# The lookup stage of a two-layer kernel on eight cores: flat order of slices, other index transfers, another order on every engine

## The chip, the cores and the metric

The kernel runs on the eight cores of one Trainium2 chip. Two cores share a batch element: both compute its first layer whole, and each gives back half of the tokens of the second. The metric is the time of the slowest core in device microseconds. Times within the kernel are microseconds from the start of the profiled execution.

## The reference

The input is x of 4 x 1024 tokens with 256 features. What matters here is the first layer and in it the feed-forward part, whose weights are not given but looked up in a table of 16 entries (gate and up 688 x 256, down 256 x 688):

```python
xn = _layernorm(x)
x = x + _L0_attn_ref(xn, ...) + _L0_ffn_ref(xn, lut, gate_idx, up_idx, down_idx)

def _ghost_linear(x, idx, lut):
    w = lut[idx]
    return jnp.einsum('bsh,oh->bso', x, w)

def _L0_attn_ref(hidden_states, ...):
    h = layernorm(hidden_states) * ln_g + ln_b
    query, keys, values = lin(h, Wq, bq), lin(h, Wk, bk), lin(h, Wv, bv)
    qw = jnp.exp(lin(query, Wqa, bqa) * scale)
    qw = qw / jnp.cumsum(qw, axis=1)
    pooled_query = jnp.cumsum(qw * query, axis=1)
    mixed_keys = pooled_query * keys
    kw = jnp.exp(lin(mixed_keys, Wka, bka) * scale)
    ...
    return pooled_keys * values
```

The second layer, with softmax attention and a routed feed-forward part, is not touched.

## The kernel before

Every product of float32 numbers is made of three matmuls: each operand is split into a high part and the rest, and high x high, low x high and high x low are added up (`split3`, lines 53 to 55). So each weight and each activation needs a high part, which ACT makes by a copy, and a low part, which is a subtraction of DVE or GpSimd. There is no scheduler: each engine runs a list of instructions written out by hand, in that order, and waits on semaphores.

**The lookup.** The weights of the feed-forward part are laid out flat, 4288 columns of 128 partitions, and made in nine slices of 432 to 512 columns (`LOOKUPS`). For a slice there are four steps (`QUADS`), each for four entries of the table. In a step DVE compares the indices with four entries (`masks`, L726: one instruction on 128 x 4n bf16), and PE multiplies the masks by the table in three bf16 parts (`look_up`, L433: 12 matmuls, each from all 128 partitions to a quarter of the PSUM rows). After four steps ACT copies the high part out (`keep`, L591) and DVE subtracts for the low part (`keep_low`, L732). There are four mask buffers and four PSUM banks: a mask waits until the lookup four steps back is done, a lookup until `keep_low` four slices back is done.

**The indices.** They arrive as int32 in five chunks of one or two slices. For a chunk `load_raw` (L315) issues two DMAs a slice, one for each half of 64 partitions; ACT converts them to bf16 (`convert`, L585); `store_rows` (L320) writes them to DRAM, its destination read as `r (j f) -> j r f` with j = 4 outermost; `load_indices` (L328) reads them back in one DMA, each row copied to four partitions. All DMAs are issued by SP, in one list, and a wait in it holds all behind it. The raw index words, the converted rows, the normalised tokens and the raw weights share memory (`stage`, `spare_sb`, `hid`, `late_rows`).

**What runs between the lookups.** PE transposes the normalised tokens (`turn`, L448; `TURNS` says after which step), makes the part of the biases that comes from ln_b (`bias_of_norm`, L461), projects the queries (`QUERIES`) and the second queries (`SECONDS`). ACT normalises (L612), copies the transposed tokens' high parts (`turned_high`, L617), makes the weights' high parts (`weight_high`, L598 and L600), adds the bias to the queries (L622), copies c_hi (L633) and takes exponentials (L638). DVE makes the low parts (`turned_low` L756, `weight_low` L740 and L743, `split_low` L762). GpSimd has set up constants and is idle until `times`.

**Behind the lookups** PE runs gate and up matmuls (`gate_and_up`) for twelve groups; ACT takes SiLU (`silu_of`, L646), DVE multiplies (`product`, L768) between the scans (`sum_up`, L776; `pool_up`, L798) and reciprocals (L787) of the attention part; GpSimd multiplies (`times` L388, `weighted` L393) and makes hid_lo (L381). The list of DVE there begins:

```python
        for c in range(KD):
            sum_up(0, 0, c)
        reciprocal(0, 0, 0)
        product(0)
        reciprocal(0, 0, 1)
```

Of the kernel before, what the change touches and what calls it, by code (L numbers as in the profile page):

```python
# [26 lines left out]
C0 = 6  # L27
# [52 lines left out]
def build(nc, a, out):  # L80
    with ExitStack() as whole:
# [27 lines left out]

        def load_ahead(sp):  # L110

            qkv, rt, gu = raw["qkv"], raw["rt"], raw["gu"]
            sp.dma_start(qkv[:], a["w_qkv"].rearrange("(k p) o -> p k o", p=P)).then_inc(raw_in["qkv"], 16)
            sp.dma_start(rt[:], a["router"].rearrange("(k p) o -> p k o", p=P)).then_inc(raw_in["qkv"], 16)
# [7 lines left out]
        idx_rows = [nc.dram_tensor(f"idx_rows{c}", [QUARTER, 4 * n], BF16) for c, n in enumerate(CHUNK_COLS)]  # L122
        with ExitStack() as layer0:
            run_layer0(nc, a, idx_rows, raw["qkv"], layer0, sem, x_sb, order, ident, mean, var, rstd, shift, (stats, pair), eps_col, routing,
                       region, load_ahead)
# [45 lines left out]
CHUNKS = [(0,), (1, 2), (3, 4), (5, 6), (7, 8)]  # L171
# [23 lines left out]
def run_layer0(nc, a, idx_rows, spare_sb, scope, sem, x_sb, order, ident, mean, var, rstd, shift, stat_raw, eps_col, routing, region,  # L195
               load_ahead):
# [6 lines left out]
    def indices(c):  # L203
# [55 lines left out]
    def acc(j):  # L259
# [3 lines left out]
             "mask_used kept x_rows stat_step root normed x_turned x_hi x_lo bias_ps bias w_hi w_lo proj_ps "  # L263
# [3 lines left out]
     mask_ok, mask_used, kept, x_rows, stat_step, root, normed, x_turned, x_hi_ok, x_lo_ok, bias_ps, bias_ok,  # L267
# [1713 lines left out]
```

## Time and profile before

| | us |
|---|---|
| median of 3 runs | 388.81 (388.53 to 389.16) |
| profiled execution, own time | 381.68 |
| its span, slowest core (core 5) | 379.7 |
| spans of the eight cores | 376.2 to 379.7 |
| lookup stage, first to last lookup | 18.3 to 78.4 |
| end of layer 0 | about 167.5 |

The span runs from the first to the last instruction of a core. Busy shares of the whole span are PE 83%, DVE 67%, ACT 50%, GpSimd 33%; they are averages over stages with different limits.

### The profile page before, as it was taken

How to read it: one execution, taken by the hardware profiler on the slowest of the kernel's cores; microseconds unless marked ns; L12 is line 12 of the kernel's file. 1: busy time of each engine (PE TensorE's matmuls, PEld its weight loads, DVE VectorE, ACT ScalarE, POOL GpSimd, SP SyncE). 2: the span in 40 equal slices, each digit the busy share in tenths (PEclk: the TensorE clock that was granted, in tenths of full speed). 3: DMA queues.
4: the chain of work that ended last, by engine and by line, in shares of the span. 5: the costliest groups of instructions: out<-in, count | busy, mean ns of one | idle time of the engine just before them, and what ended most of it. 6: DMA issues, size and time to landing. Idle time of an engine off the chain costs nothing.

```text
span 379.7 us, 5454 instructions; the slowest of 8 cores (376.2 to 379.7 us)
## 1 busy us (share of the span) xinstructions
PE 317.0 (83%) x1979; PEld 199.3 (52%) x1979; DVE 252.9 (67%) x400; ACT 188.1 (50%) x335; POOL 126.5 (33%) x128
## 2 busy tenths in 40 slices
PE   0078969796998997958994989989899999998975
PEld 0043735464776786856973867777523323322224
DVE  3567735889979599373579576777698888850004
ACT  2295742331344511437574424424477777787671
POOL 8400000038626453406975658646301001010000
PEclk9998988899699898996989899999999999999999
DMA  4976281059000000007059992000000000000001
GB/s 87 254 195 185 52 237 58 2 148 293 24 0 0 2 1 3 0 9 210 0 180 195 176 183 45 0 2 0 1 2 1 3 0 4 0 1 3 0 0 57
DMA packets 21608, 24.79 MB, mean 65 GB/s; under 512 B 3774, under 2 KB 18766, under 8 KB 21582
## 3 DMA queue, kind: packets, MB, share of 16 engines
q1 hardware_dynamic: 21582, 24.44, 26.5%
q8 instruction: 16, 0.26, 0.3%
q14 instruction: 10, 0.08, 0.1%
HBM read 20.41 MB, written 3.98 MB: 64 GB/s over the span
## 4 chain that ended last, share of the span: by engine, by line
PE 37%; DVE 7%; ACT 4%; POOL 4%; issue 2%; DMA 1%; ACTq 0%; DVEq 0%; POOLq 0%
PE ps L1432 8%; PE ps L1414 7%; PE ps L1422 5%; PE ps L1344 2%; PE ps L53 2%; PE ps L54 2%; PE ps L55 2%; POOL k_stack L1272 2%; PE ps L1389 2%; PE ps L1393 2%; PE ps L1391 2%; ACT parts L1608 2%; ACT parts L1624 1%; DVE half_max L1727 1%; DVE equal L1764 1%
## 5 line engine op out<-in xcount | busy, mean ns | idle before, releaser
L1608 ACT ACTIVATE parts<-ps 128x512 f32<-128x512 f32 x128 | 65.8, 600 | 23.2 <-PE ps L1414 23.2
L1817 DVE TENSOR_REDUCE half_max<-ps 128x1 f32<-128x512 f32 x90 | 56.0, 682 | 8.2 <-PE ps L1422 8.0
L433 PE MATMUL ps<-mask,table 128*32 128x464 bf16 (+2 forms) x432 | 30.7, 441 | 26.4 <-DVE mask L726 26.3
L1414 PE MATMUL ps<-q_stack,k_stack 99*128 99x512 bf16 x128 | 45.3, 382 | 4.6 <-ACT parts L1608 3.2
L388 POOL TENSOR_TENSOR stage<-stage 128x512 f32<-128x512 f32 x8 | 14.7, 1856 | 72.1 <-DVE stage L776 72.1
L433 PEld LDWEIGHTS ps<-mask,table 128*32 128x32 bf16 x432 | 11.9, 111 | 42.3 <-issue 24.8
L1432 PE MATMUL ps<-parts,v_sb 128*32 128x512 f32 x256 | 34.1, 605 | 0.1
L1727 DVE TENSOR_REDUCE half_max<-ps 128x1 f32<-128x512 f32 x38 | 26.1, 687 | 12.1 <-PE ps L1344 12.1
L1422 PE MATMUL ps<-k_stack,q_stack 96*128 96x512 bf16 x90 | 33.7, 380 | 0.4 <-DVE half_max L1817 0.4
L1414 PEld LDWEIGHTS ps<-q_stack,k_stack 99*128 99x128 bf16 x128 | 11.7, 97 | 39.2 <-ACT parts L1608 24.7
L53 PE MATMUL ps<-xt_hi,gu_hi 128*128 128x512 f32 (+2 forms) x56 | 27.8, 496 | 2.7 <-DVE qkv L1748 2.7
L787 DVE RECIPROCAL stage<-stage 128x512 f32<-128x512 f32 x8 | 26.7, 3342 | 0.0
L726 DVE TENSOR_SCALAR mask<-region,entry 128x1856 bf16<-128x1856 bf16 (+2 forms) x36 | 23.7, 710 | 4.3 <-PE ps L433 2.5
L53 PE MATMUL ps<-xt_hi,f_hi 128*116 128x512 f32 (+1 forms) x48 | 20.3, 424 | 4.5 <-DVE hid L768 4.5
L381 POOL TENSOR_TENSOR hid_lo<-hid,hid_hi 116x512 fp32r<-116x512 f32 (+1 forms) x12 | 16.3, 1361 | 21.4 <-ACT hid_hi L652 21.4
L54 PE MATMUL ps<-xt_hi,gu_lo 128*128 128x512 f32 (+2 forms) x56 | 22.1, 395 | 0.0
L1254 POOL TENSOR_TENSOR m_parts<-neg_max,zeros 128x16 bf16<-128x16 f32 x4 | 0.9, 220 | 63.6 <-DVE neg_max L1813 63.6
L55 PE MATMUL ps<-xt_lo,gu_hi 128*128 128x512 f32 (+2 forms) x56 | 22.0, 393 | 0.0
L1235 POOL TENSOR_TENSOR hid_parts<-qkv,hid_parts 128x512 fp32r<-128x512 f32 (+1 forms) x13 | 17.2, 1321 | 13.3 <-ACT hid_parts L1601 13.3
L1824 DVE RECIPROCAL inv<-ps 128x16 f32<-128x16 f32 x4 | 1.0, 258 | 30.9 <-PE ps L1441 30.9
L54 PE MATMUL ps<-xt_hi,f_lo 128*116 128x512 f32 (+1 forms) x48 | 20.0, 417 | 0.0
L55 PE MATMUL ps<-xt_lo,f_hi 128*116 128x512 f32 (+1 forms) x48 | 19.8, 414 | 0.0
(239 smaller groups left out, 775.3 us busy)
## 6 DMA issues: line engine op xcount, KB each, us to landing
k_stack<-k_parts SPq DMA_DIRECT2D x24, 128.0 KB, 5.0
region<-idx_rows SPq DMA_DIRECT2D x2, 976.0 KB, 8.4
k_parts<-parts SPq DMA_DIRECT2D x4, 384.0 KB, 2.6
q_stack<-q_parts SPq DMA_DIRECT2D x24, 64.0 KB, 5.0
region<-in_gate_w SPq DMA_DIRECT2D x2, 704.0 KB, 8.9
region<-in_up_w SPq DMA_DIRECT2D x2, 704.0 KB, 7.1
dn<-in_down_w SPq DMA_DIRECT2D x1, 1408.0 KB, 9.4
x_sb<-in_x SPq DMA_DIRECT2D x2, 512.0 KB, 6.2
```

The lines of the kernel that those rows point to most:

```text
L53: pe.matmul(out, w_hi, x_hi, start=first, stop=False, skip_group_check=True)
L54: pe.matmul(out, w_lo, x_hi, start=False, stop=False, skip_group_check=True)
L55: return pe.matmul(out, w_hi, x_lo, start=False, stop=last, skip_group_check=True)
L433: ins = pe.matmul(ps[j * QUARTER:(j + 1) * QUARTER, i % LOOK_BANKS, 0:cols], table[:, r, quad, :], mask[:, n % MASKS, j, 0:cols], start=(q ...
L726: dve.tensor_scalar(mask[:, m % MASKS, :, 0:n], indices(c)[:, :, lo:lo + n], entry[:, quad:quad + 1], None, ALU.is_equal).then_inc(mask_ok, 1)
L787: dve.reciprocal(sums[:, u, :], sums[:, u, :]).then_inc(recip_ok, 1)
L1414: pe.matmul(ps[:, n % 3, :], k_stack[hg][0:ROWS + PART, j, s * P:(s + 1) * P], q_stack[hg][0:ROWS + PART, j, :], start=True, stop=True).th ...
L1422: pe.matmul(ps[:, max_bank(g, u), :], q_stack[g][0:ROWS, j, qt * P:(qt + 1) * P], k_stack[g][0:ROWS, j, kh * BLK:(kh + 1) * BLK], start=Tr ...
L1432: ins = pe.matmul(o_ps[32 * j:32 * j + VW, :], v_sb[:, s, h, :], probs[:, s % 2, j, :], start=(s == 0), stop=(s == KT - 1))
L1608: act.activation(probs[:, s % 2, j, :], ps[:, (HG * t + j) % 3, :], ACT.Exp, scale=1.0 / HD ** 0.5).then_inc(exp_ok, 1)
L1727: dve.tensor_reduce(half_max[:, u // HU, u % HU:u % HU + 1], misc, AX.X, ALU.max, negate=True).then_inc(first_reduced, 1)
L1817: dve.tensor_reduce(half_max[:, g % 2, u:u + 1], ps[:, max_bank(g, u), :], AX.X, ALU.max, negate=True).then_inc(reduced, 1)
```

## The change

The nine slices come in flat order: six of gate and up, then three of down. The indices come in six chunks. A raw chunk is one DMA: both halves of the indices side by side on 64 partitions, the even chunks on the lower 64, the odd ones on the upper 64; the rows are stored as they stand and read back in two DMAs. ACT therefore converts twice the columns on half the partitions. The raw k, ka and v weights move to where the second layer's qkv weights will lie; ACT scales them there in place, GpSimd makes their low parts, and the second layer's qkv load waits for that. The lists of all engines are reordered. In a step the PSUM quarters are written in the order 0, 2, 1, 3.

```diff
-LOOKUPS = []
-for _c in range(C0):
-    LOOKUPS.append((4 * sum(F0C[:_c]), 4 * F0C[_c]))
-    if _c % 2:
-        LOOKUPS.append((GU0 + (_c - 1) * D, 2 * D))
+LOOKUPS = [(4 * sum(F0C[:c]), 4 * F0C[c]) for c in range(C0)] + [(GU0 + c * D, 2 * D) for c in range(0, C0, 2)]
-CHUNKS = [(0,), (1, 2), (3, 4), (5, 6), (7, 8)]
+CHUNKS = [(0,), (1, 2), (3, 4), (5, 6), (7,), (8,)]
...
-    TURNS = {(0, 3): [(0, 0), (0, 1), (0, 2), (0, 3)], (2, 1): [(1, 0)], (2, 2): [(1, 1)], (2, 3): [(1, 2), (1, 3)]}
-    QUERIES = {(2, 3): [0, 1, 2, 3]}
-    SECONDS = {(3, 1): [0], (3, 3): [1], (4, 3): [2, 3]}
+    TURNS = {(0, 3): [(0, 0), (0, 1), (0, 2), (0, 3)], (1, 1): [(1, 0)], (1, 3): [(1, 1)], (2, 1): [(1, 2)],
+             (2, 3): [(1, 3)]}
+    QUERIES = {(3, 1): [0, 1], (3, 3): [2, 3]}
+    SECONDS = {(4, 1): [0, 1], (5, 1): [2], (5, 3): [3]}
...
         def load_raw(c):
...
-            for i in CHUNKS[c]:
...
-                for h in range(2):
-                    sp.dma_start(raw_idx[c][halves[h], at:at + n], a["idx"][0:HALF_P, h, lo:lo + n]
-                                 ).then_inc(raw_idx_in[c % 2], 16)
+            sp.dma_start(raw_idx[c].rearrange("p (h f) -> p h f", h=2), a["idx"][0:HALF_P, :, lo:lo + CHUNK_COLS[c]]
+                         ).then_inc(raw_idx_in[c % 2], 16)
...
-            sp.dma_start(idx_rows[c].ap().rearrange("r (j f) -> j r f", j=4), row_idx[c]).then_inc(row_idx_out[c % 2], 16)
+            sp.dma_start(idx_rows[c].ap(), row_idx[c]).then_inc(row_idx_out[c % 2], 16)
...
-            copies = idx_rows[c].ap().rearrange("r (e f) -> r e f", e=1).broadcast_to([QUARTER, 4, 4 * CHUNK_COLS[c]])
-            sp.dma_start(indices(c).rearrange("p j f -> p (j f)"), copies).then_inc(idx_in[c % 2], 16)
+            for q in range(2):
+                rows = idx_rows[c].ap()[q * QUARTER:(q + 1) * QUARTER, :]
+                copies = rows.rearrange("r (e f) -> r e f", e=1).broadcast_to([QUARTER, 4, n])
+                sp.dma_start(indices(c).rearrange("p j f -> p (j f)")[:, q * n:(q + 1) * n], copies
+                             ).then_inc(idx_in[c % 2], 16)
...
         load_raw(0)
         load_raw(1)
+        for t, name in ((lut, "lut"), (entry, "entry")):
...
         store_rows(0)
...
         load_indices(0)
         store_rows(1)
         load_raw(2)
+        load_indices(1)
+        load_raw(3)
+        store_rows(2)
         sp.dma_start(ln_g[:], a["ln_g"]).then_inc(w_first_in, 16)
         sp.dma_start(ln_b[:], a["ln_b"]).then_inc(w_first_in, 16)
         load_weights(("q", "qa"), w_first_in)
-        load_indices(1)
-        store_rows(2)
-        load_raw(3)
+        load_indices(2)
         load_raw(4)
-        load_indices(2)
         store_rows(3)
+        load_raw(5)
         store_rows(4)
+        load_indices(3)
+        store_rows(5)
+        load_indices(4)
+        load_indices(5)
         load_weights(("k", "ka", "v"), w_in)
-        load_indices(3)
-        load_indices(4)
...
         load_ahead(sp)
+        sp.wait_ge(w_lo_ok, 5)
+        load_ahead_qkv(sp)
```

On GpSimd, ahead of `times(0, 0)`:

```diff
+        for n, w in enumerate((WK, WKA, WV)):
+            pool.wait_ge(w_hi_ok, n + 3)
+            pool.tensor_tensor(w_lo[:, w, :, :], w_raw[w], w_hi[:, w, :, :], ALU.subtract).then_inc(w_lo_ok, 1)
```

On PE, `bias_of_norm(WQ)` waits for all low parts of the tokens (`x_lo_ok`, 4 * KD) and comes after step (2, 3); those of WK and WV move from behind step (6, 1) to behind the last lookup, ahead of `gate_and_up(0)`. On ACT:

```diff
-            if w in (WQ, WK, WV):
+            if w in (WK, WV):
+                act.wait_ge(bias_ps, 3 * KD)
+                for k in range(KD):
+                    act.activation(w_raw[w][:, k, :], w_raw[w][:, k, :], ACT.Copy, scale=ln_g[:, k:k + 1]
+                                   ).then_inc(w_scaled, 1)
+                act.wait_ge(w_scaled, (2 if w == WV else 1) * KD)
+                ins = act.activation(w_hi[:, w, :, :], w_raw[w], ACT.Copy)
...
         normalise(0)
+        keep(0)
         convert(2)
-        keep(0)
-        for t in range(2 * KD - 1):
+        for t in range(2 * KD):
             turned_high(0, t)
+        normalise(1)
+        convert(3)
+        keep(1)
+        for t in range(KD):
+            turned_high(1, t)
+        keep(2)
+        for t in range(KD, 2 * KD):
+            turned_high(1, t)
         weight_high(WQ)
         act.wait_ge(w_first_in, 6 * 16)
         weight_high(WQA)
...
+        convert(4)
+        convert(5)
         act.wait_ge(bias_ok, 2)
         for c in range(KD):
             query(0, c)
             split_high(0, 0, c)
-        convert(4)
+        keep(3)
         for c in range(KD):
             query(1, c)
-        keep(3)
         for c in range(KD):
             exponential(0, 0, c)
-        for c in range(KD):
             split_high(0, 1, c)
         keep(4)
+        keep(5)
         for c in range(KD):
             exponential(0, 1, c)
-        keep(5)
+        keep(6)
+        keep(7)
+        keep(8)
         act.wait_ge(w_in, 6 * 16)
         weight_high(WK)
         weight_high(WKA)
         weight_high(WV)
-        keep(6)
-        keep(7)
-        keep(8)
         silu_of(0)
```

And on DVE, where `weight_low` of the three late weights is gone and the two scans `sum_up(0, 0, c)` are taken from behind `keep_low(8)` to ahead of slice 7's masks, the new list from behind `keep_low(0)` on is, with its loops written out short:

```
turned_low(0, 0 to 3)
masks(1, 0 to 3)      masks(2, 0 and 1)    turned_low(1, 0 and 1)   keep_low(1)
masks(2, 2 and 3)     turned_low(1, 2 and 3)   keep_low(2)
masks(3, 0 and 1)     bias_of(WQ)  weight_low(WQ)  bias_of(WQA)  weight_low(WQA)
masks(3, 2 and 3)     masks(4, 0 and 1)    split_low(0, 0, both)    keep_low(3)
masks(4, 2 and 3)     masks(5, 0)          split_low(0, 1, both)    keep_low(4)
masks(5, 1 to 3)      masks(6, 0 and 1)    keep_low(5)              masks(6, 2 and 3)
sum_up(0, 0, both)
masks(7, 0 and 1)     keep_low(6)          masks(7, 2 and 3)
masks(8, 0 and 1)     keep_low(7)          masks(8, 2 and 3)        keep_low(8)
bias_of(WK)  bias_of(WKA)  bias_of(WV)     reciprocal(0, 0, 0)      product(0)
```

## Rows read from the trace of the kernel before

**Rows 1.** The page's first line.

```profile
span 379.7 us, 5454 instructions; the slowest of 8 cores (376.2 to 379.7 us)
```

**Rows 2.** Stretches of core 5: busy us of PE, PEld, DVE, ACT, POOL, clock, DMA.

```profile
4.00:6.00 2.00, 0.00 (x0) 0.00 (x0) 1.12 (x2) 0.00 (x0) 1.93 (x4) 1.00 0.81 172
...
14.00:16.00 2.00, 0.00 (x0) 0.00 (x0) 2.00 (x7) 0.00 (x0) 0.00 (x0) 1.00 0.96 245
...
17.00:80.00 63.00, 51.99 (x543) 29.07 (x544) 41.25 (x78) 33.43 (x60) 0.00 (x0) 0.89 0.45 118
...
42.00:44.00 2.00, 2.00 (x10) 1.59 (x9) 1.31 (x3) 1.97 (x4) 0.00 (x0) 1.00 0.29 96
...
72.00:74.00 2.00, 2.00 (x28) 0.84 (x24) 2.00 (x5) 0.00 (x0) 0.00 (x0) 0.50 0.03 8
```

**Rows 3.** Waits of PE from 17 to 80 us: total, times, longest.

```profile
PE ps L433 <- DVE mask L726: 26.3, 5, 18.3
```

**Rows 4.** Timeline of SP: start, duration, line, transfer, count.

```profile
1.81 3.70 SPq L315 DMA_DIRECT2D stage<-in_idx  x6
...
6.91 0.67 SPq L320 DMA_DIRECT2D idx_rows<-qkv  x1
...
11.02 0.61 SPq L328 DMA_DIRECT2D region<-idx_rows  x1
...
38.94 5.84 SPq L320 DMA_DIRECT2D idx_rows<-late_rows  x2
```

**Rows 5.** Timeline of PE; in brackets the idle time before and its releaser.

```profile
18.29 4.83 PE L433 MATMUL ps<-mask,table 128*32 128x464 bf16 x48 [18.29 <-DVE mask L726]
...
38.91 0.48 PE L53 MATMUL ps<-xt_hi,w_hi 128*128 128x512 f32 x1
...
44.74 1.38 PE L433 MATMUL ps<-mask,table 128*32 128x464 bf16 x24
...
55.26 2.51 PE L433 MATMUL ps<-mask,table 128*32 128x464 bf16 x24 [3.36 <-DVE mask L726]
...
65.92 1.95 PE L461 MATMUL ps<-ln_b,stage 128*128 128x1 f32 x16
...
71.09 5.25 PE L433 MATMUL ps<-mask,table 128*32 128x432 bf16 x72 [1.93 <-DVE mask L726]
...
78.42 0.49 PE L53 MATMUL ps<-xt_hi,f_hi 128*116 128x512 f32 x1
```

**Rows 6.** Timeline of DVE.

```profile
28.99 3.87 DVE L726 TENSOR_SCALAR mask<-region,entry 128x1856 bf16<-128x1856 bf16 x6
...
52.76 1.29 DVE L762 TENSOR_TENSOR c_lo<-stage,c_hi 128x512 fp32r<-128x512 f32 x2 [5.00 <-ACT c_hi L633]
...
79.85 1.21 DVE L776 TENSOR_TENSOR_SCAN stage<-one,stage 128x512 f32<-128x512 f32 x1
...
82.50 3.35 DVE L787 RECIPROCAL stage<-stage 128x512 f32<-128x512 f32 x1
...
85.77 0.63 DVE L768 TENSOR_TENSOR hid<-hid,ps 116x512 f32<-116x512 f32 x1
```

**Rows 7.** Timeline of ACT.

```profile
22.84 0.96 ACT L585 ACTIVATE qkv<-stage 128x928 bf16<-128x928 int32 x1
...
28.18 2.06 ACT L612 ACTIVATE stage<-x_sb,shift,rstd 128x256 f32<-128x256 f32 x4
...
67.07 0.91 ACT L598 ACTIVATE w_hi<-stage,ln_g 128x256 fp32r<-128x256 f32 x2 [1.61 <-PE ps L461]
...
79.16 1.28 ACT L646 ACT_TABLE_LOAD   x1
...
80.45 0.60 ACT L646 ACTIVATE hid<-ps 116x512 f32<-116x512 f32 x1
```

**Rows 8.** Timeline of GpSimd.

```profile
81.24 3.48 POOL L388 TENSOR_TENSOR stage<-stage 128x512 f32<-128x512 f32 x2 [67.30 <-DVE stage L776]
...
87.24 1.29 POOL L381 TENSOR_TENSOR hid_lo<-hid,hid_hi 116x512 fp32r<-116x512 f32 x1
```

More of the change, by code:

```diff
@@ L431, in look_up @@
             for r in range(PART):
-                for j in range(4):
-                    ins = pe.matmul(ps[j * QUARTER:(j + 1) * QUARTER, i % LOOK_BANKS, 0:cols], table[:, r, quad, :],
-                                    mask[:, n % MASKS, j, 0:cols], start=(quad == 0 and r == 0),
+                for q, h in ((0, 0), (0, 1), (1, 0), (1, 1)):
+                    rows = slice((2 * h + q) * QUARTER, (2 * h + q + 1) * QUARTER)
+                    ins = pe.matmul(ps[rows, i % LOOK_BANKS, 0:cols], table[:, r, quad, :],
+                                    mask[:, n % MASKS, 2 * q + h, 0:cols], start=(quad == 0 and r == 0),
                                     stop=(quad == QUADS - 1 and r == PART - 1), skip_group_check=True)
@@ L856, in _ @@
         keep_low(0)
-        for t in range(2 * KD - 1):
+        for t in range(2 * KD):
             turned_low(0, t)
+        dve.wait_ge(*indices_arrived(1))
+        masks(1, range(QUADS))
+        masks(2, (0, 1))
+        for t in range(KD):
+            turned_low(1, t)
+        keep_low(1)
+        masks(2, (2, 3))
+        for t in range(KD, 2 * KD):
+            turned_low(1, t)
+        keep_low(2)
+        dve.wait_ge(*indices_arrived(2))
+        masks(3, (0, 1))
         dve.wait_ge(w_first_in, 6 * 16)
@@ L863, in _ @@
         weight_low(WQA)
[L864 to L872 removed]
+        masks(3, (2, 3))
+        masks(4, (0, 1))
         for c in range(KD):
             split_low(0, 0, c)
[L875 to L879 removed]
         keep_low(3)
@@ L882, in _ @@
         dve.wait_ge(*indices_arrived(3))
-        masks(5, (0, 1))
+        masks(5, (0,))
+        for c in range(KD):
+            split_low(0, 1, c)
         keep_low(4)
-        masks(5, (2, 3))
+        masks(5, (1, 2, 3))
         masks(6, (0, 1))
@@ L888, in _ @@
         masks(6, (2, 3))
-        dve.wait_ge(w_in, 6 * 16)
-        bias_of(WK)
-        weight_low(WK)
-        bias_of(WKA)
-        weight_low(WKA)
-        bias_of(WV)
-        weight_low(WV)
+        for c in range(KD):
+            sum_up(0, 0, c)
         dve.wait_ge(*indices_arrived(4))
@@ L902, in _ @@
         masks(8, (2, 3))
-        dve.wait_ge(constants, 2)
         keep_low(8)
-        for c in range(KD):
-            sum_up(0, 0, c)
+        dve.wait_ge(w_in, 6 * 16)
+        for w in (WK, WKA, WV):
+            bias_of(w)
         reciprocal(0, 0, 0)
```

108 lines of the change are left out of this document (48 added, 60 removed).

## The prediction

> **What bounds the kernel now.** I read the page first, then the stretches of the front of the kernel, then the waits and the engines' timelines there. The span is 379.7 us [rows 1], and the change touches only what runs before about 80 us. From 17 to 80 us no engine is full: of 63 us PE is busy 52, DVE 41, ACT 33, GpSimd 0 [rows 2]. So no engine's total sets this stage, but who waits for whom. PE waits for masks 26.3 us, 18.3 of it ahead of the first lookup [rows 3]. The circle is: masks (DVE), lookup (PE), keep (ACT), keep_low (DVE), next masks; whatever stands between two of these in an engine's fixed order is paid by all.
>
> A lookup step is 12 matmuls. 24 of them take 1.38 us with a tail of the last at full rate, 2.51 us at half rate [rows 5]: 0.66 or 1.2 us a step. At 72 to 74 us the granted clock is 0.50 [rows 2], the level of 1.2 GHz; PE had stood idle 1.93 us just before [rows 5]. A mask costs DVE 0.64 us (six in 3.87 [rows 6]).
>
> I call T the end of the last lookup, 78.42 us [rows 5]. Behind it DVE runs two scans (79.85 to 82.50, 2.65 us), a reciprocal of 3.35, and the first product at 85.77, that is T+7.35 [rows 6]. DVE then has nearly no gap for 25 us, and PE, ACT and GpSimd hang on its order, so I carry a shift of the first product to the end one for one.
>
> **The start.** Before, lut, entry and six raw-index loads are issued ahead of store_rows(0), the loads from 1.81 to 5.51; from the first of them to the store at 6.91 it is 5.1 us [rows 4]. Now raw chunk 0 is issued first, at about 0.8, in one DMA. Its convert covers 928 columns on 64 partitions instead of 464 on 128. ACT pays by columns, 0.96 us for 928 [rows 7], so chunk 0 costs about 0.4 more: 0.8 + 5.1 + 0.4 = 6.3. The store and the x loads behind it leave 0.6 us earlier. From that store to the index load at 11.02 it is 4.1 us for 116 KB [rows 4]. The old store walked four quarters in its outermost dimension; while a later one of them (issued from 38.94 on [rows 4]) ran alone, 42 to 44 us, the DMA engines were busy 0.29 of the time, against 0.96 in the x loads [rows 2]. Now it is 64 plain rows. I take 1.2 us off store and x together (bounds 0 and 2.1, half of the 4.1). The start gains 1.8 us, range 0.6 to 2.7. The lut's chain moves back, but only the first matmul at 18.29 needs it, and DVE is free ahead of x.
>
> The share of 0.29 is near four engines of sixteen. The Trainium skill, page DMA: Bandwidth & Descriptors, section on why a DMA increments its semaphore by 16 and not by 1, says that a DMA runs on the largest number of engines up to 16 that divides the slowest dimension of both its sides; by it the old store has four and the new one sixteen, and the gain would stand near the upper bound.
>
> **Slices 0 to 2.** First lookup 16.5, its four steps end 21.3 (4.83 us at half rate [rows 5]). Now keep(0) is ahead of convert(2), which has 1856 columns: at most twice 0.96, I take 1.7. Four high parts of about 0.53 end at 25.8, DVE's low parts at 26.4, and there the masks of slice 1 start, before at 28.99 [rows 6]. Chunk 1's indices no longer stand behind six weight loads. ACT: normalise(1), 4.0 us (half of it is in [rows 7]), to 29.8; convert(3) to 31.5; keep(1), two high parts to 33.5. DVE: two low parts, keep_low(1), masks(2, 2 and 3) to 36.3. PE ends slice 2 at 37.2. keep(2), two high parts and their low parts end at 39.5.
>
> **Queries.** bias_of_norm(WQ) now waits for all eight low parts and runs 39.5 to 40.5; WQ's high part 41.6, its low part 42.4. Before, the first query matmul ran at 38.91 [rows 5]: a new wait of 3.5 us, covered in part by two steps of slice 3 that go ahead. 24 matmuls, four queries, take 5.8 us (38.91 to 44.74 [rows 5]), a pair 2.8 with its lead. Two queries, two steps, two queries end at 49.4. Before, the same stood there by about 48.8 (44.74, four steps, a second query of 1.4). Here the change is behind. Then two steps and two second queries to 53.5, two steps to 54.8; slice 4 ended at 57.7 before (55.26 + 2.51 [rows 5]). This gain comes from c_hi: DVE stood 5.0 us behind it [rows 6] with keep_low(3) and masks(4) queued behind, and PE lost 3.36 us [rows 5]. Now masks(4) and masks(5, 0) are ahead of split_low(0, 1).
>
> Converts 4 and 5 (1024 columns, 1.05 us each) run 42.2 to 44.2, behind WQ's and WQA's high parts. SP waits in store_rows(4) for the first; load_indices(3), store 5, index loads 4 and 5 and the late weights queue behind it. Chunk 3's load leaves at 43.9; PE needs its mask at 54.6 and stands until then on other work, so 9 us of cover for a load of 944 KB. The late weights leave at about 51 to 54 and are wanted at T.
>
> **To the last lookup.** PE waits 2 us ahead of step (5, 1), whose mask is behind split_low and keep_low(4). With two second queries and slice 6 it is at 65.0. DVE runs two scans (2.65) ahead of masks(7), so PE waits 2 us again, as it waited 1.93 for the weights' low parts (2.3 us of DVE that are gone). Six steps took 5.25 us there, in part at half rate [rows 5]; I charge the same. T = 74.7, 3.7 us earlier, 1.9 of it from the order.
>
> **Behind T.** PE runs the 16 bias matmuls, 1.95 us [rows 5], which lay before slice 7. ACT can begin only when both biases are made, since it scales w_raw in place: WK 0.91 [rows 7] and a copy of 0.6, WKA 0.5, WV 1.5, to T+5.6; table load 1.28 and SiLU 0.60 [rows 7], T+7.5. DVE, rid of the scans, has its reciprocal done at T+5.8 and waits 1.7. The product starts at T+7.5 for T+7.35: the scans' 2.65 us are paid back. GpSimd's three subtractions, 1.29 each by its nearest row [rows 8], follow ACT to T+7.5; WK's is there at T+4.9 and PE's projection comes at T+7.5. Two multiplications (3.48 as a pair [rows 8], 2.6 at best) and weighted(0, 0) end at T+11.4 to T+12.3; DVE wants it at T+14. Cover 2 us; each us of delay beyond it would be lost whole.
>
> **At no cost:** the order of PSUM quarters in a step (as many matmuls); twelve index loads for five (0.55 us of SP each, in its idle time); wide slices last; keep(5) ahead of the second exponentials (their scans come after T); the qkv load behind w_lo (no reader in this layer; without the cover it would cost some 5 us).
>
> Sum: -1.8 (start) -1.9 (order) +0.1 (behind T) = -3.6 us, on the profiled execution's 381.7 (its span and 2.0 around it). The median is 388.8, 7.1 above it; no row says where these lie, so the change goes over unscaled: **385.2**.
>
> **Rivals.**
> A, as above: 0.40.
> B, the 2 us gap in slice 5 drops PE to half rate, as 1.93 us did: two steps at most +1.1, a second query +1.3 for 1.4 at full rate, 0.7 covered. 386.9: 0.20.
> C, the start gives nothing. A raw load now is one piece of up to 464 KB into 64 partitions. Raw loads ran at 172 GB/s at 4 to 6 us, x at 245 [rows 2]; if large pieces hold the queue, 1.8 is lost: 387.0: 0.12. The Trainium skill, page SBUF — State Buffer, section Door 1 (the DMA port swizzle), says 64 partitions reach half the ports: 196 GB/s at 1 MiB where 128 get 328. By it the two first raw loads, 696 KB, take 3.6 us as an estimate, and this rival is that rule.
> D, more: slice 7 at full rate (0.7), start 2.7 (0.9 more), less half rate behind T (up to 2): 383: 0.08.
> E, no change: T moves less than 1 us, or GpSimd's multiplications come 3 us later than here: 388.8: 0.07.
> F, slower. From 37 to 62 us PE works in short pieces, with waits at 37.8, 40.5 and 41.8. If the clock stays at half there, each us of full-rate work costs one more. The stretch holds 17.8 us of it (10 steps, 8 queries). From 3.6 us doubled the change gains nothing; with a third, 5.8, it ends at 391.0: 0.13. Against it: from 38.9 to 51.9 PE ran this mixture at full rate.
>
> A measurement of this kernel tells 0.2%, 0.8 us, from no change. Faster: A to D less their edges, 0.77; same 0.09; slower 0.14. 382.0 to 389.0 leaves out F and the edges of the rest; A alone is 383.8 to 386.6.
>
> **What would show it.** First lookup 16.5; masks of slice 1 at 26.4; first query 42.4; T 74.7; the product at T+7.5 behind ACT's scaling; DVE never behind an index DMA. A first lookup after 17.7 is C; a clock of 0.5 in most of 40 to 55 us is F. I am wrong if DVE waits for chunk 3, or if the product comes after T+9.

## The result, and the profile after

| | us |
|---|---|
| predicted | 385.2 (382.0 to 389.0) |
| changed kernel, median of 4 runs | 391.07 (389.75 to 391.21) |
| kernel before, median of 4 runs | 388.67 (383.04 to 389.16) |
| ratio of the undisturbed runs | 1.021 (1.015 to 1.027) |
| the same two kernels in another series, 10 and 26 runs | 383.67 and 381.44, ratio 1.0045 (1.0020 to 1.0069) |

The change is slower: by the medians of this series 2.4 us or 0.6%. The ratio of 1.021 sets the changed kernel against the one run of before at 383.04, since the comparison drops its other three. Why both kernels have a time near 382 and one near 390 is the main finding below. The counts of pairs of cores below leave out every pair in which a core took over 391.5 us.

The page after, and the cores: span and mean granted clock.

```profile
span 389.0 us, 5454 instructions; the slowest of 8 cores (381.8 to 389.0 us)
```

```profile
core 0: 386.9 us, clock 0.889
core 1: 389.0 us, clock 0.891
...
core 6: 381.8 us, clock 0.951
core 7: 381.9 us, clock 0.955
```

Before, all eight stood at 0.946 to 0.959, and the span was 379.7 [rows 1]. Here are stretches of core 1 before (first fence) and after (second), with the same columns as [rows 2].

```profile
83.00:87.00 4.00, 4.00 (x19) 3.15 (x18) 4.00 (x3) 1.08 (x2) 2.54 (x2) 1.00 1.08 299
...
100.00:140.00 40.00, 36.83 (x180) 29.87 (x180) 32.10 (x28) 15.95 (x22) 19.34 (x13) 0.96 0.00 1
180.00:230.00 50.00, 44.34 (x235) 35.46 (x235) 34.97 (x63) 23.98 (x43) 36.39 (x32) 0.93 0.82 148
250.00:370.00 120.00, 111.01 (x636) 44.53 (x635) 73.59 (x124) 79.80 (x152) 12.75 (x28) 0.99 0.00 1
```

```profile
83.00:87.00 4.00, 4.00 (x18) 3.15 (x17) 2.06 (x3) 3.68 (x7) 4.00 (x4) 0.91 0.97 271
88.00:92.00 4.00, 4.00 (x17) 3.20 (x16) 4.00 (x2) 0.60 (x1) 4.00 (x4) 0.81 0.99 280
100.00:140.00 40.00, 38.39 (x171) 32.06 (x170) 30.31 (x29) 16.71 (x23) 17.52 (x12) 0.76 0.00 1
180.00:230.00 50.00, 46.45 (x219) 39.09 (x218) 30.49 (x55) 24.66 (x42) 33.72 (x30) 0.74 0.62 140
250.00:370.00 120.00, 113.41 (x642) 49.35 (x644) 81.24 (x133) 76.42 (x148) 21.42 (x36) 1.00 0.00 1
```

The granted clock has a third level, 0.81, beside 1.00 and 0.50. It comes at about 85 us, 7 us behind the last lookup, returns after every fall to 0.50, and is gone by 250 us, though TensorE stays 95% busy. Cores 6 and 7 don't have it.

The timelines of core 1 that answer to [rows 4] to [rows 8]. SP:

```profile
0.81 1.32 SPq L320 DMA_DIRECT2D stage<-in_idx  x2
...
5.57 0.52 SPq L325 DMA_DIRECT2D idx_rows<-qkv  x1
...
8.20 1.22 SPq L336 DMA_DIRECT2D region<-idx_rows  x2
```

DVE (the first mask; slice 1; the reciprocal, product, reciprocal, scans, and second product behind the lookups):

```profile
18.74 0.70 DVE L753 TENSOR_SCALAR mask<-region,entry 128x1856 bf16<-128x1856 bf16 x1 [1.09 <-DMA region<-idx_rows]
...
29.52 3.76 DVE L753 TENSOR_SCALAR mask<-region,entry 128x1856 bf16<-128x1856 bf16 x6
...
80.80 3.34 DVE L816 RECIPROCAL stage<-stage 128x512 f32<-128x512 f32 x1
86.08 0.69 DVE L795 TENSOR_TENSOR hid<-hid,ps 116x512 f32<-116x512 f32 x1 [1.94 <-ACT hid L674]
86.69 3.35 DVE L816 RECIPROCAL stage<-stage 128x512 f32<-128x512 f32 x1
89.95 4.38 DVE L805 TENSOR_TENSOR_SCAN stage<-one,carry,stage 128x512 f32<-128x512 f32 x2
94.25 2.21 DVE L827 TENSOR_TENSOR_SCAN stage<-one,stage 128x512 f32<-128x512 f32 x1
96.39 0.65 DVE L795 TENSOR_TENSOR hid<-hid,ps 116x512 f32<-116x512 f32 x1
```

GpSimd behind the lookups:

```profile
82.31 3.80 POOL L416 TENSOR_TENSOR w_lo<-qkv,w_hi 128x512 fp32r<-128x512 f32 x3 [68.53 <-ACT w_hi L622]
86.07 2.53 POOL L406 TENSOR_TENSOR stage<-stage 128x512 f32<-128x512 f32 x2
88.55 1.29 POOL L411 TENSOR_TENSOR stage<-stage 128x512 f32<-128x512 f32 x1
89.80 1.29 POOL L399 TENSOR_TENSOR hid_lo<-hid,hid_hi 116x512 fp32r<-116x512 f32 x1
91.04 2.21 POOL L411 TENSOR_TENSOR stage<-stage 128x512 f32<-128x512 f32 x1
```

The last lookup ends at 78.6 on this core. The product comes 7.5 us later and waits 1.94 us for ACT. The index load is issued at 8.20 for 11.02, yet the first mask is no earlier.

One core misleads, so here are the medians over the eight cores of one profiled execution each, in us. "0.81" says in how many pairs of cores (0 and 1, 2 and 3, ...) this level lasted up to about 240 us. "To layer 1" ends at the second layer's first instruction on ACT. Each column from the second to the fifth is a length from the point before it.

| | first lookup | to last lookup's end | to product 0 | to product 1 | to layer 1 | layer 1 starts | 0.81 |
|---|---|---|---|---|---|---|---|
| before | 18.9 | 58.0 | 7.3 | 9.2 | 71.0 | 164.6 | 0 |
| changed, first series | 18.7 | 59.2 | 7.5 | 10.3 | 74.8 | 170.2 | 3 |
| changed, second series (r1) | 18.7 | 58.6 | 7.5 | 10.3 | 72.6 | 167.4 | 0 |
| e1 old transfers | 17.5 | 56.7 | 7.5 | 10.3 | 72.6 | 164.9 | 0 |
| e2 DVE's low parts | 18.3 | 61.3 | 7.7 | 9.9 | 71.0 | 168.5 | 0 |
| e4 old query order | 19.1 | 61.9 | 7.5 | 10.3 | 72.6 | 171.0 | 0 |
| e9 late weights at the old place | 18.4 | 60.9 | 7.2 | 9.2 | 72.5 | 169.2 | 1 |
| e11 rest | 18.2 | 58.9 | 7.5 | 9.3 | 71.0 | 166.3 | 0 |
| e16 old transfers and rest | 17.4 | 57.8 | 7.5 | 9.3 | 71.0 | 163.8 | 0 |

### The profile page after: what moved, and what is told of

Its sections match the earlier page's. It is cut to its first block, busy times and chain, and to the rows that moved or that the text cites. A ratio compares the mean times of both kernels' runs of the same rounds, so it can differ in the third digit from the quotient of the medians.

```text
span 389.0 us, 5454 instructions; the slowest of 8 cores (381.8 to 389.0 us)
## 1 busy us (share of the span) xinstructions
PE 329.5 (85%) x1979; PEld 210.9 (54%) x1979; DVE 252.6 (65%) x395; ACT 193.4 (50%) x338; POOL 128.7 (33%) x131
## 4 chain that ended last, share of the span: by engine, by line
PE 44%; DVE 7%; ACT 3%; issue 1%; DMA 1%; ACTq 0%
PE ps L1458 8%; PE ps L1440 7%; PE ps L1448 5%; PE ps L53 4%; PE ps L54 3%; PE ps L55 3%; PE ps L1370 2%; PE ps L1415 2%; PE ps L1417 2%; PE ps L1419 2%; ACT parts L1634 2%; DVE half_max L1753 1%; PE ps L1323 1%; PE ps L1467 1%; PE ps L1401 1%
## 5 line engine op out<-in xcount | busy, mean ns | idle before, releaser
L456 PE MATMUL ps<-mask,table 128*32 128x464 bf16 (+2 forms) x432 | 28.3, 408 | 29.5 <-DVE mask L753 29.5
L456 PEld LDWEIGHTS ps<-mask,table 128*32 128x32 bf16 x432 | 10.3, 103 | 44.4 <-issue 23.8
L53 PE MATMUL ps<-xt_hi,gu_hi 128*128 128x512 f32 (+2 forms) x56 | 30.1, 538 | 0.4 <-DVE qkv L1774 0.4
L416 POOL TENSOR_TENSOR w_lo<-qkv,w_hi 128x512 fp32r<-128x512 f32 x3 | 3.8, 1290 | 68.5 <-ACT w_hi L622 68.5
L53 PE MATMUL ps<-xt_hi,f_hi 128*116 128x512 f32 (+1 forms) x48 | 21.5, 447 | 3.0 <-DVE hid L795 3.0
L54 PE MATMUL ps<-xt_hi,gu_lo 128*128 128x512 f32 (+2 forms) x56 | 23.7, 423 | 0.0
L55 PE MATMUL ps<-xt_lo,gu_hi 128*128 128x512 f32 (+2 forms) x56 | 23.6, 421 | 0.0
L55 PE MATMUL ps<-xt_lo,f_hi 128*116 128x512 f32 (+1 forms) x48 | 21.3, 444 | 0.0
L54 PE MATMUL ps<-xt_hi,f_lo 128*116 128x512 f32 (+1 forms) x48 | 21.3, 443 | 0.0
```

Source lines behind the costliest of these rows:

```text
L53: pe.matmul(out, w_hi, x_hi, start=first, stop=False, skip_group_check=True)
L54: pe.matmul(out, w_lo, x_hi, start=False, stop=False, skip_group_check=True)
L55: return pe.matmul(out, w_hi, x_lo, start=False, stop=last, skip_group_check=True)
L456: ins = pe.matmul(ps[rows, i % LOOK_BANKS, 0:cols], table[:, r, quad, :], mask[:, n % MASKS, 2 * q + h, 0:cols], start=(quad == 0 and r == 0),
```

## The experiments

Kernels of one series ran on the same chip, beside the kernel before; e1, e2, e4 with r1; e5 to e8; e9 to e11 with r3; e12 to e15; e16 and e17.

**r1, the changed kernel again.**

> The changed kernel as it stands, beside runs of the kernel before on the same chip. Theory 1 (the order costs): on cores with a mean granted clock near 0.95 it takes about 382 us where the kernel before takes 376 to 377, and the 5 us lie before the end of layer 0 (about 169.5 for 164.6). Theory 2 (the clock alone costs): where the clock is equal the two take the same within 1 us, and only cores at 0.89 are longer. Both say that a core at 0.89 is about 6 us longer than one at 0.95.

Measured 383.67, 1.0045 (1.0020 to 1.0069). In r1's profile 0.81 shows on all cores from 86 to 89 us on, but only until the clock falls to 0.50 at 92 to 98 us; then it is back at 1.00, but for 0.7 to 2.7 us of 0.81 on four cores at about 100 and 3 us on two at 187. What is left is the change's own loss: +2.8 us at the start of the second layer, between the 5 us of the one theory and the 1 us of the other.

**e1, the old index transfers.** Raw loads of 128 partitions, one index load a chunk, four quarters a store; the new order stays.

```diff
-            sp.dma_start(raw_idx[c].rearrange("p (h f) -> p h f", h=2), a["idx"][0:HALF_P, :, lo:lo + CHUNK_COLS[c]]
-                         ).then_inc(raw_idx_in[c % 2], 16)
+                for h in range(2):
+                    sp.dma_start(raw_idx[c][halves[h], at:at + n], a["idx"][0:HALF_P, h, lo:lo + n]
+                                 ).then_inc(raw_idx_in[c % 2], 16)
...
-            sp.dma_start(idx_rows[c].ap(), row_idx[c]).then_inc(row_idx_out[c % 2], 16)
+            sp.dma_start(idx_rows[c].ap().rearrange("r (j f) -> j r f", j=4), row_idx[c]).then_inc(row_idx_out[c % 2], 16)
```

> The changed kernel with the index transfers of the kernel before: raw loads of 128 partitions in two DMAs a slice, 128-partition converts, stores with four outermost quarters, one index load a chunk; order of engines and six chunks stay. If the 64-partition form costs: ACT busy 3.6 us less, slice 1's masks 0.8 us and the first query about 1.5 us earlier against the first lookup, last lookup 1 to 2 us earlier. If the form helps the start: the first lookup is 0.5 to 1.8 us later than in the changed kernel and the last lookup with it. If neither, within 0.5 us.

Measured 381.17, 0.9997 (0.9970 to 1.0024). The first lookup comes 1.2 us earlier and the last 3.0 us earlier than in r1. Other profiles of these two front ends lie closer together: with the old transfers e12, e13 and e16 have 58.1, 57.8 and 57.8 us from first to last lookup for e1's 56.7, and their last lookup ends at 75.8, 75.2 and 75.5; with the new ones the first series, r3, e11 and e15 have 58.9 to 59.2 and 77.6 to 78.2. So the new transfers cost 2 to 3 us. Of these ACT's converts are to be seen: 0.98 + 1.75 + 1.74 + 1.77 + 1.04 + 1.05 = 8.3 us in the changed kernel, 4.8 in this one. In e1 the last lookup ends 2.6 us ahead of the kernel before, and nothing of it reaches the second layer.

**e2, DVE makes the late low parts.**

```diff
-            pool.tensor_tensor(w_lo[:, w, :, :], w_raw[w], w_hi[:, w, :, :], ALU.subtract).then_inc(w_lo_ok, 1)
+            dve.tensor_tensor(w_lo[:, w, :, :], w_raw[w], w_hi[:, w, :, :], ALU.subtract).then_inc(w_lo_ok, 1)
```

> The changed kernel, but DVE makes the low parts of the three late weights, between its first reciprocal and the second, where it waits 1.9 us for the SiLU; GpSimd makes none. If GpSimd's multiplications come late and share a port with DVE's scans: they start 3.8 us earlier, the two scans before the second product take 3.3 us instead of 4.4, first to second product 9.2 to 9.9 us instead of 10.3 although DVE does 0.7 more there; end of layer 0 is 0 to 1 us earlier. Rival, GpSimd is not on the path: first to second product 11.0, all of layer 0 0.7 us later.

Measured 384.5, 1.0076 (1.0047 to 1.0105). GpSimd's multiplications no longer stand behind the low parts and begin while DVE makes masks. DVE, then GpSimd of core 1:

```profile
68.80 3.17 DVE L749 TENSOR_SCALAR mask<-region,entry 128x2048 bf16<-128x2048 bf16 x2
```

```profile
67.54 3.88 POOL L406 TENSOR_TENSOR stage<-stage 128x512 f32<-128x512 f32 x2 [53.75 <-DVE stage L801]
```

In the changed kernel the same pair of masks takes 1.41 us:

```profile
70.80 1.41 DVE L753 TENSOR_SCALAR mask<-region,entry 128x2048 bf16<-128x2048 bf16 x2
```

Here it takes 3.17 and ends only after GpSimd's second multiplication does, at 71.42. TensorE waits for it, and the stage is 2.7 us longer. The Trainium skill, page SBUF — State Buffer, section on the two separate sides, says that DVE and GpSimd share one port pair as an exclusive lock, which the one that starts first holds for its whole instruction; of DVE's instructions it names those in a two-port mode and those with two inputs in SBUF. The trace agrees, here (3.17 us for 1.41) and in e15 (4.38 us for 3.34). e5, with GpSimd held back, has the stage at 58.9 us again.

**e4, the old places of turns and queries.** `TURNS`, `QUERIES`, `SECONDS` and the lists of ACT, DVE and SP around them as before, the rest as changed.

```diff
-    QUERIES = {(3, 1): [0, 1], (3, 3): [2, 3]}
-    SECONDS = {(4, 1): [0, 1], (5, 1): [2], (5, 3): [3]}
+    QUERIES = {(2, 3): [0, 1, 2, 3]}
+    SECONDS = {(3, 1): [0], (3, 3): [1], (4, 3): [2, 3]}
```

> The changed kernel with the order of the kernel before up to slice 5 on all engines and SP (q weights loaded early, bias of WQ behind two of the first transposes, queries behind slice 2, second queries behind slices 3 and 4); new index transfers, flat slices, and everything from slice 6 on stay. If the late queries cost: first query about 20.5 us behind the first lookup instead of 26, last lookup 57 us or less behind the first instead of 59 to 60, so layer 0 ends 2 to 3 us earlier than in the changed kernel. If the order of the queries costs nothing, within 0.5 us of the changed kernel.

Measured 384.8, 1.0065 (1.0045 to 1.0084). From first to last lookup it takes 61.9 us for 58.6: with the new transfers the new order is worth 3.3 us in that stage, and the expectation of 57 us or less fell.

**e5, e6, e7: GpSimd held back until the lookups are done; with the old transfers; with SiLU first.**

```diff
+        wait(pool, kept_lo, NL)
         times(0, 0)
```

> The changed kernel, but DVE makes the three late low parts (in the gap ahead of the first product) and GpSimd's multiplications times(0, 0) and times(0, 1) wait until keep_low(8) is done, so that they no longer run beside the masks of slices 7 and 8. Theory (DVE and GpSimd get in each other's way): a pair of masks takes 1.4 us again, the last lookup ends at 77.5 us as in the changed kernel and not at 79.5 as in the run with DVE's low parts alone, the multiplications are done before DVE's next scans, so the first product to the second takes 9.2 to 9.9 us for 10.3, and the second layer begins near 71.0 us behind the second product for 72.6: it starts near 166, and the time is 0.3 to 0.5% below the changed kernel, no more than 0.1% above the kernel before. Rival (the loss behind the first product hangs on the projections' or the weights' order, not on GpSimd): 10.3 and 72.6 stay, time as the changed kernel's.

> The same, and the index transfers, converts and index layout as before the change (all of the change but its two lossy parts: new order of slices, chunks and engines). Theory: the gains and the losses add up by stage: last lookup at 74.6 us, first product 7.7 us behind it, 9.2 to 9.9 to the second, 71.0 to the second layer at 163, 1.5 us ahead of the kernel before: 0.3 to 0.5% faster than it. Rival (what is won in the lookup stage is lost again whatever GpSimd does): the second layer starts at 165 as in the run with the old transfers alone, time the same as before.

> The same, and ACT takes the first SiLU (with its table load) ahead of the three late weights' high parts; DVE makes the late low parts behind the first product. Theory (the first product waits for ACT only): it comes when the reciprocal is done, about 5.9 us behind the last lookup for 7.7, and the keys' projection is still in time at about 8; another 1.5 us, so 0.7 to 0.9% faster than before. Rival (the keys' projection becomes the wait, since their weights come 1.9 us later): the second product does not move, and the time is that of the run without this edit.

Measured 389.68 (1.0219), 387.72 (1.0159) and 388.61 (1.0177), beside 381.74 for the kernel before: 7.5 us worse than expected in e5 and e6 and 10 in e7. The stage went as expected (e5: 58.9 us for e2's 61.3; e6: last lookup at 75.1), though the first product came at 8.3 and not at 7.7. But the level 0.81 lasted in 8 of 16, 14 of 22 and 13 of 24 undisturbed pairs of cores, and in none of 64 of the kernel before. In e6's profile the two pairs without it start the second layer's work 71.0 to 72.6 us behind the second product, those with it after 74.1, and their second layer takes 216 to 217.6 us for 211 to 213. In e7 the second product did not come earlier than in e6 (19.0 us behind the last lookup for 18.2), as its rival said.

**e8, GpSimd's part alone in the kernel before.**

```diff
+        for n, w in enumerate((WK, WKA, WV)):
+            pool.wait_ge(w_hi_ok, n + 3)
+            pool.tensor_tensor(w_lo[:, w, :, :], w_raw[:, w, :, :], w_hi[:, w, :, :], ALU.subtract).then_inc(w_lo_ok, 1)
```

> The kernel before with one part of the change: ACT scales the late weights in place and GpSimd makes their three low parts, at the place in ACT's list where the kernel before has them (ahead of keep(6)); the scans wait for the last of them. Theory (GpSimd beside DVE's masks slows both): the masks of slice 7 that run beside a subtraction take twice their 0.7 us each, ACT holds keep(6) about 2 us longer, and the 2.3 us that DVE no longer spends there are given back: the last lookup moves by less than 1 us, the time by less than 0.3% either way. Rival (DVE's relief counts whole): the last lookup comes 1.9 us earlier and the time is 0.5% lower.

Measured 383.13, 1.0037 (1.0011 to 1.0063); no pair at 0.81. GpSimd's part brings no gain by itself. Its second layer starts at 166.4 us for 164.6: 7 of its 8 cores have one more fall of the clock to 0.50 at 142 to 146 us, and it starts 72.5 us behind the second product for 71.0.

**r3, e9, e10, e11: what brings 0.81.** e9 and e10 put the k, ka and v weights' work back ahead of the last slices, e10 with the old index transfers too; e11 gives TensorE a rest:

```diff
         gate_and_up(0)
+        pe.wait_ge(hid_ok, 1)
         for g in range(1, 2 * C0):
```

> The changed kernel again, beside the next three. In its profiles TensorE's granted clock fell to 0.81 a few us behind the last lookup: for some 10 us in one series (the time was then 0.45% above the kernel before), up to 240 us in pairs of cores in another (2.1%). Either may come; what counts is what the next three do on the same chip.

> The changed kernel with the k, ka and v weights' work at its old place on every engine: biases on TensorE behind step (6, 1), high parts on ACT ahead of keep(6), low parts on DVE ahead of masks(7), scans behind keep_low(8), and nothing of it on GpSimd. Theory (0.81 comes because ACT, DVE, GpSimd and TensorE work at once behind the last lookup): the level 0.81 is gone or rarer, the second product comes 9.2 us behind the first and the second layer 71.0 behind that; the last lookup comes some 2 us later than in the changed kernel (79.5), so the time without any 0.81 would be 0.3% above before. Rival (0.81 comes from the lookups' order, wide slices last, or from the higher share of busy TensorE in the lookup stage): it stays, with its cost of 4 to 8 us where it lasts.

> The same with the old index transfers too: of the change only the order of slices and of the lookup stage's other work is left. Theory: last lookup at 76.5 to 77, as before; no 0.81; time within 0.3% of before. Rival (the order alone brings 0.81): 0.81 behind the last lookup.

> The changed kernel, but TensorE waits behind gate_and_up(0) until the first product is made, some 3.5 us of rest where it otherwise works without a pause for 17 us. Theory (the level hangs on TensorE's unbroken work behind the last lookup): 0.81 does not come, the clock is at 0.50 for some us after the rest instead, and the second product moves by less than 1 us, since TensorE waits 3.5 us for it anyway. Rival (it hangs on what went before, or on the other engines): 0.81 comes all the same, and the rest costs 1 to 3 us on top.

| | median | undisturbed pairs with lasting 0.81 |
|---|---|---|
| before | 382.08 | 0 of 98 |
| r3 | 390.4 | 16 of 24 |
| e9 | 384.72 | 3 of 43 |
| e10 | 381.34 | 5 of 39 |
| e11 | 387.18 (380.41 to 390.64) | 6 of 44 |

Both ways make the level rarer, neither wholly; the expectations of e10 and e11 that it would not come fell. In e11 every one of the six is the pair 6 and 7; its five runs without it have 380.4 to 383.0, and against these alone its ratio is 1.000 (0.996 to 1.004). In the changed kernel the level hangs on the work that was moved behind the last lookup and on TensorE working on without a rest there. It is not the only way to it: on the chip of e12 to e15 the kernel before, with that work at its old place, has it too.

**e12 to e15.**

```diff
-        hidden_low(0)
         weighted(0, 1)
+        hidden_low(0)
```

is e15's edit; e12 is e1 with the rest, e13 is e1 again, and e14 is the kernel before with the rest.

> The changed kernel with the index transfers, converts and layout as before, and with the rest of TensorE behind gate_and_up(0) until the first product is made. Theory (losses add up: 3 us of transfers, the level 0.81, GpSimd's part): last lookup at 74.6, first product 7.5 later, second 9.3 later, second layer 71.0 later, at 162.5 for 164.6 in the kernel before: 2 us or 0.5% faster, where no pair shows 0.81. Rival (the time won ahead brings 0.81 back, rest or not): pairs at a mean clock of 0.89, time 1 to 2% above before.

> The run with the old transfers again, without the rest, on this chip. Theory: as in its first series but for the level: where the chip holds 0.81 up to 240 us, 386 to 389 us, otherwise 381. Rival (0.81 came from the new transfers): no 0.81 here.

> The kernel before with the same rest of TensorE behind gate_and_up(0). Theory (the rest only helps by keeping the level 0.81 away, and before has none): within 0.2%. Rival (rest and half clock behind it help or harm by themselves, through the later stages): the second layer begins over 0.8 us earlier or later.

> The changed kernel with one swap on GpSimd: hid_lo of the first group behind weighted(0, 1), so that GpSimd is idle when DVE's two scans behind the second reciprocal begin. Theory (a DVE instruction that needs the shared path waits for the end of GpSimd's): the two scans take 3.4 us for 4.4, and the second product comes 9.3 us behind the first for 10.3. Rival (they contend by share of time, whoever is first): 4.4 and 10.3 stay.

| | median | undisturbed pairs with lasting 0.81 |
|---|---|---|
| before | 388.69 | 52 of 90 |
| e12 | 386.54 of six; 379.5 of the three in which no core took over 391.5 us (378.93 to 379.57) | 1 of 20 |
| e13 | 387.88 | 35 of 40 |
| e14 | 382.9 | 0 of 16 |
| e15 | 390.24 | 40 of 44 |

On this chip the kernel before has the level too, and its time is that of the first series. My theory for e14 (no effect) fell: with the rest no pair has it, and the kernel before gets faster: 1.5% by the medians of all runs, ratio 0.9815 (0.9770 to 0.9861) against the nine of its 23 runs that the comparison keeps. e12 against the same nine is 0.973 (0.969 to 0.977), by the medians 379.5 for 388.69, or 2.4%; e13, without the rest, 0.9952 (0.9932 to 0.9973). e12's figure rests on three runs: its other three took 393.5, 395.4 and 409.2 us, each with a pair of cores far behind the rest, and why is not known. e16 below is the same kernel in twelve runs without one like them. The expectation of 386 to 389 us for e13 held. Stretches of e13's core 0, then of e12's core 1:

```profile
83.00:87.00 4.00, 4.00 (x17) 3.31 (x16) 3.00 (x2) 2.08 (x4) 4.00 (x4) 0.82 0.96 259
...
100.00:140.00 40.00, 38.39 (x181) 32.59 (x180) 31.62 (x27) 17.33 (x24) 17.95 (x13) 0.81 0.00 1
180.00:230.00 50.00, 46.40 (x223) 38.92 (x221) 33.07 (x59) 25.46 (x43) 33.00 (x30) 0.77 0.71 134
```

```profile
83.00:87.00 4.00, 3.35 (x8) 2.53 (x9) 4.00 (x3) 0.40 (x1) 3.58 (x3) 0.50 1.01 307
88.00:92.00 4.00, 4.00 (x16) 3.17 (x15) 4.00 (x2) 0.00 (x0) 4.00 (x3) 0.85 0.71 235
100.00:140.00 40.00, 36.07 (x184) 29.09 (x182) 33.36 (x29) 15.21 (x21) 21.37 (x14) 1.00 0.00 1
180.00:230.00 50.00, 44.50 (x241) 35.64 (x240) 36.03 (x64) 24.05 (x44) 36.44 (x32) 0.97 0.67 148
```

The rest itself in e12, on TensorE's timeline: 3.47 us without work, the clock then at 0.50 until 89 us, and full speed behind it. In e14 the rest is longer, 5.0 us.

```profile
83.66 0.77 PE L53 MATMUL ps<-xt_hi,f_hi 128*116 128x512 f32 x1 [3.47 <-DVE hid L795]
```

e15 settles the other loss. DVE, then GpSimd of its core 4:

```profile
84.09 3.35 DVE L816 RECIPROCAL stage<-stage 128x512 f32<-128x512 f32 x1
87.35 3.34 DVE L805 TENSOR_TENSOR_SCAN stage<-one,carry,stage 128x512 f32<-128x512 f32 x2
```

```profile
85.98 1.30 POOL L411 TENSOR_TENSOR stage<-stage 128x512 f32<-128x512 f32 x1
87.58 2.03 POOL L411 TENSOR_TENSOR stage<-stage 128x512 f32<-128x512 f32 x1 [0.31 <-DVE stage L816]
```

GpSimd is idle when the scans begin, and they take 3.34 us; in the changed kernel it is 0.15 us into hid_lo, and they take 4.38. Product 1 comes 9.3 us behind product 0 on all eight cores. So here the one that starts first delays the other until its instruction ends. e11, e12 and e16 show the same between the cores of one execution: where hid_lo starts 0.14 to 0.23 us ahead of the scan the second product comes 10.3 us behind the first (two cores of eight in each), where it starts 1.0 us behind it 9.3 (six of eight).

**e16, e17.** e17 is the kernel of e12 with ACT's order changed:

```diff
+        silu_of(0)
         act.wait_ge(w_in, 6 * 16)
         weight_high(WK)
         weight_high(WKA)
         weight_high(WV)
-        silu_of(0)
```

> The run with the old transfers and the rest once more. Theory: 379 to 380 us on any chip; where the kernel before has no pair at 0.89 (381 to 382 us) that is 0.5% faster, where it has them 2.5%.

> The same, and ACT takes the first SiLU ahead of the late weights' high parts, so that the first product comes 6 us behind the last lookup for 7.5 and TensorE rests 1.5 us less. Theory (a short rest is not enough): pairs at 0.89 come back, time above the run without this edit, unless the chip shows none. Rival (any rest will do, and ACT is what the first product waits for): no 0.89, and the second product 0 to 1.5 us earlier.

Measured 379.82, 0.9946 (0.9920 to 0.9973), and 382.24, 1.0010 (0.9984 to 1.0035); this chip shows the lasting level in no kernel (0 of 92 pairs before). So e12's kernel gains 0.5% on it, and not by the lasting level: against e1, the same kernel without the rest, the second product is 9.3 us behind the first for 10.3, and the second layer 71.0 behind that for 72.6. The rest makes hid_lo start behind the scan on six of eight cores, and these six are also those without the additional fall to 0.50 described below. In e17 TensorE rests 1.4 us and 0.81 is back for a while: on all eight cores, from 86 to 90 us on and for 6 to 15 us, where e16 has it there on two. On core 2, the rest and a stretch behind it:

```profile
81.94 0.49 PE L53 MATMUL ps<-xt_hi,f_hi 128*116 128x512 f32 x1 [1.39 <-DVE hid L795]
```

```profile
88.00:92.00 4.00, 3.10 (x12) 2.06 (x10) 1.65 (x2) 0.00 (x0) 4.00 (x4) 0.81 1.06 355
```

The first product is 2.0 us earlier, the second 2.4 us further behind it, and the second layer 2.5 us further behind that. Which of this is the shorter rest and which the later low parts isn't told apart.

## Why the prediction was wrong

**Where it held.** The lengths within the changed lookup stage: from the first lookup to slice 1's masks 9.9 us forecast and 9.9 on core 1, 9.6 in r1; to the first query 25.9 and 26.1; to the end of the last 58.2 and 58.6; to the product 7.5 and 7.5, behind ACT's scaling. DVE never waited for chunk 3. The 58.2 is in part luck: in r1 slice 6 ended 50.0 us behind the first lookup for 48.5 forecast, and the last steps, charged in part at half rate, ran at full rate. So the failure lies in what these lengths were set against and in what came behind.

**The start, -1.8 forecast, -0.2 measured.** The first lookup comes at 18.7 (median) and not at 16.5. Issuing went better than forecast: the store at 5.57 for 6.3, the index load at 8.20 for 11.02 [rows 4]. But from its issue to the first mask it took 10.5 us, before 6.4 (11.02 to 17.44). By the medians of the eight cores the index load was issued 3.3 us earlier than before (7.9 for 11.2), yet its data landed at 17.5 for 17.8, and x at 14.9 for 15.2. From 10 to 16 us the DMA engines of core 1 were busy 0.93 of the time or more: with the queue this full, an earlier issue did not bring the data earlier. That is rival C's result (0.12). e1 says how much was form: its index load is issued at 10.3, 2.4 us later than in the changed kernel, and lands at 16.5, 1.0 us earlier, and the first lookup is 1.2 us earlier. How that divides between 64 partitions and the split of the index load in two was not tried. Rival E's first condition came true as well: T moved by less than 1 us (77.8 and, in r1, 77.5 for 77.1 by the medians).

**The order, -1.9 forecast, +0.6 measured.** The forecast length of the changed stage was right; the length of the old one was not. I took 18.3 to 78.4, that is 60.1 us, from the one core of the page [rows 5]. It is an outlier: it alone had its clock fall both at 54 to 61 and at 71 to 74 us; the median of the eight is 58.0. The new order does gain (3.3 us in e4, 1.3 between before and e1, less by e12, e13 and e16), and the new transfers take 1 to 2 us of it back within the stage.

**The rest of the layer, carried one for one.** It was not. The step "Cover 2 us" for GpSimd looked only at when weighted(0, 0) is wanted. That held, but GpSimd's multiplications begin 4.5 us and its hid_lo 2.2 us later against the first product than before ([rows 8], [rows 6]), and that put hid_lo into DVE's scans: +1.1 us, shown by e15 and between the cores of e11, e12 and e16. Another 1.6 us came from one more fall to 0.50, some 50 us behind the second product, in 7 of 8 cores of r1 and 1 of 8 before. In both kernels TensorE has the same gap of 2.27 us there, and only in one does the clock fall. In e11, e12 and e16 the two cores with this fall are the two on which hid_lo got ahead of the scan; but in e8 seven of eight have it without that. What decides it isn't settled.

**The sum on a chip without lasting 0.81.** -0.2 + 0.6 + 0.2 + 1.1 + 1.6 = +3.3 by the medians of the parts, +2.8 at the start of the second layer, +2.2 in the time; -3.6 was forecast.

**The level 0.81 was in no rival.** F feared the half clock in slices 3 to 5. It did come there, on all eight cores of r1 from 42 to 46 us on, for 3.4 us on seven of them; before, it came at 54 to 57 on three cores and at 67 to 71 on the others, so the stage has hardly more of it than before. Instead the lasting 0.81, some 3 us in the first layer and 4 to 5 in the second (216 for 212), decides between 382 and 390 us. The starting median of 388.8, with a profiled execution at 381.7 beside it, most likely held it already: these are the 7.1 us of which I wrote "no row says where these lie". The clocks of those three runs were not recorded, but in the series of e12 to e15 the kernel before has the same 388.7 us, with 52 of 90 pairs at 0.89. What I carried over unscaled was a cost that the change could give or take. In the first series the changed kernel had the level in 10 of 16 pairs.

The Trainium skill, page TensorE: Matmul & The Clock Gate, section Seeing it yourself, describes a peak-current limiter that puts a whole die at 13/16 of the clock once three of its cores run dense matmuls, and holds it while the load lasts. The level, 0.81, agrees. Two things differ, and there the measurements decide: here it comes by pairs of cores (in the first series cores 4 and 5 had it and 6 and 7 of the same die not), and it went at about 240 us with TensorE still 95% busy.

## What to carry to other kernels

When a median lies percents above its own profiled execution, look at the clocks of every run before predicting: that difference may be a level that the change can switch on or off, and be larger than all the work moved. Take the baseline of a stage as a median over the cores, not from the page's slowest one. And where TensorE has slack behind it, a rest of some 3.5 us may cost nothing and keep the clock up, as in e12 and e14; try it ahead of the densest stretch, and look at what else it shifts.

## What the runs showed of the hardware

- TensorE's granted clock has a third level, 0.81; in every run listed the two cores of a pair either both had it for long or both not. Its frequency differs by chip: in the kernel before 0 of 98, 0 of 92, 0 of 64 and 2 of 102 pairs on four, 52 of 90 on a fifth.
- A rest of TensorE behind the lookups, 3.5 us (5.0 in e14), lowered it from 35 of 40 pairs to 1 of 20 (e13, e12), from 52 of 90 to none of 16 (before, e14), and from 16 of 24 to 6 of 44 (r3, e11), and in the profiles no stage from the first product to the second layer grew by more than 0.1 us.
- A DVE scan or a bf16 mask that meets a running GpSimd instruction waits for its end: 4.38 us for 3.34, and 3.17 for 1.41.
- ACT's int32 to bf16 converts go by columns, not partitions: 1.75 us for 64 x 1856, 0.98 for 64 x 928, and in the kernel before 0.96 for 128 x 928 [rows 7].
- The fastest version found is e12's kernel: the new order with the old transfers and the rest. It took 379.5 us in three of six runs of one series, 2.4% below the kernel before by the medians, and 379.8 us in twelve runs of another, 0.5% below.
